# TensorE's signals moved from matmuls to drains behind them

**Profile.** One profiled execution on the slowest core, in us unless ns is written; L12 is line 12 of the kernel. 1 busy time (PEld: TensorE's weight loads), 2 busy tenths in 40 slices (PEclk: granted clock), 3 DMA queues, 4 the chain that ended last, 5 costly groups with the idle time before them and its releaser, 6 DMA issues.

```text
span 2206.4 us, 37413 instructions
## 1 busy us (share of the span) xinstructions
PE 1895.5 (86%) x9234; PEld 1557.5 (71%) x9234; DVE 1470.4 (67%) x3208; ACT 1312.2 (59%) x2691; POOL 1639.5 (74%) x1689
## 2 busy tenths in 40 slices
PE   5988888888888888888878899899898889899897
PEld 4767667767667666666667777777777777777776
DVE  5565665565665665665656777777777777777776
ACT  5766666666666666665545555565555555565553
POOL 7777777777777777777477777777777777777773
PEclk9999999999999999999989999999999999999998
DMA  8999998999998999998677777777777778777772
GB/s 257 343 318 298 311 301 290 314 307 300 302 299 295 328 306 310 306 299 291 211 225 212 209 231 222 220 221 226 223 224 221 230 215 231 220 215 221 222 221 80
DMA packets 347353, 566.93 MB, mean 257 GB/s; under 512 B 48105, under 2 KB 213605, under 8 KB 347285
## 3 DMA queue, kind: packets, MB, share of 16 engines
q1 hardware_dynamic: 267098, 347.29, 49.9%
q0 software_dynamic: 79824, 218.08, 31.9%
q10 hardware_dynamic: 362, 0.85, 0.1%
HBM read 499.54 MB, written 66.49 MB: 257 GB/s over the span
## 4 chain that ended last, share of the span: by engine, by line
POOL 56%; issue 19%; DMA 10%; PE 9%; DVE 3%; ACT 2%; DVEq 0%; ACTq 0%; POOLq 0%
POOL m_all L564 56%; DMA m_all<-y_scratch,src_u 6%; DMA m_all<-in_x,src_p 3%; PE bank L999 3%; PE bank L1024 2%; DVE bank L1319 1%; PE bank L1055 1%; PE bank L896 1%; DMA win_i<-in_dst 1%; PE bank L969 1%; ACT m_all L739 0%; DVE m_all L1307 0%; PE bank L1072 0%; PE bank L948 0%; PE bank L981 0%
## 5 line engine op out<-in xcount | busy, mean ns | idle before, releaser
L564 POOL DMA_INDIRECT m_all<-y_scratch,src_u x831 | 814.2, 980 | 259.4 <-issue 239.4
L564 POOL DMA_INDIRECT m_all<-in_x,src_p x816 | 801.3, 982 | 248.8 <-issue 242.7
L999 PE MATMUL bank<-m_all,sel 128*128 128x257 f32 x1664 | 461.8, 401 | 148.7 <-ACT m_all L739 146.9
L1055 PE MATMUL bank<-w1m_sb,e_all 128*128 128x256 f32 x2076 | 525.7, 394 | 0.6 <-issue 0.6
L1307 DVE TENSOR_TENSOR m_all<-bank,m_all 128x512 f32<-128x512 f32 x416 | 285.3, 690 | 296.1 <-DMA m_all<-in_x,src_p 254.7
L999 PEld LDWEIGHTS bank<-m_all,sel 128*128 128x128 f32 x1664 | 303.2, 194 | 249.9 <-ACT m_all L739 132.1
L774 ACT ACTIVATE m_hi<-bank 128x512 fp32r<-128x512 f32 x416 | 248.1, 596 | 379.5 <-DVE bank L1319 378.3
L739 ACT ACTIVATE m_all<-m_all 128x512 f32<-128x512 f32 x416 | 262.0, 630 | 353.5 <-DVE m_all L1307 352.0
L1319 DVE TENSOR_TENSOR bank<-bank,m_all 128x512 f32<-128x512 f32 x416 | 290.1, 697 | 247.8 <-DMA m_all<-y_scratch,src_u 213.3
L1055 PEld LDWEIGHTS bank<-w1m_sb,e_all 128*128 128x128 f32 x2076 | 389.3, 198 | 46.1 <-issue 1.3
L1072 PE MATMUL bank<-m_lo,sel 128*128 128x256 f32 x831 | 267.0, 344 | 117.6 <-DVE m_lo L1325 116.7
(11 more groups left out here) (176 smaller groups left out, 1977.5 us busy)
## 6 DMA issues: line engine op xcount, KB each, us to landing
e_all<-in_edge SPq DMA_DIRECT2D x416, 256.0 KB, 5.2
e_all<-in_edgeT SPq DMA_DIRECT2D x208, 256.0 KB, 4.0
ez<-in_edgeT SPq DMA_DIRECT2D x104, 384.0 KB, 5.0
z_scratch<-zc SPq DMA_DIRECT2D x104, 384.0 KB, 6.4
e_all<-z_scratch SPq DMA_DIRECT2D x104, 256.0 KB, 4.0
e_all<-in_edgeT SPq DMA_DIRECT2D x104, 128.0 KB
e_all<-z_scratch SPq DMA_DIRECT2D x104, 128.0 KB
m_all<-y_scratch,src_u POOLq DMA_INDIRECT x831, 3.7
```

The lines of the kernel that those rows point to most:

```text
L564: pool.indirect_dma_start(out=m_sb[n % ROUND][:, t, :], out_offset=None, in_=table, in_offset=bass.IndirectOffsetOnAxis(ap=sources(g, u), ...
L999: return pe.matmul(psum[:, 0:D + 1], selection[:, u, :].bitcast(F32), m_all[:, slot, u % 2, 0:D + 1], start=(u == 0), stop=(u == TILES - 1 ...
L1055: last = pe.matmul(z_bank(s)[:, t * D:(t + 1) * D], eT_sb[s % ERING][:, k, t * P:(t + 1) * P], w1m_sb[:, k, :], start=(k == 0), stop=(k == ...
```

**Starting point.**

| quantity | value |
|---|---|
| median of 3 runs | 2207.81 us (2204.1 to 2212.18) |
| profiled execution, its own time | 2208.27 us |
| its span | 2206.4 us |
| PE (matmul) busy | 1895.5 us, 86% |
| POOL busy | 1639.5 us, 74% |
| DVE busy | 1470.4 us, 67% |
| ACT busy | 1312.2 us, 59% |
| chain that ended last | POOL 56%, issue 19%, DMA 10%, PE 9% |
| mean granted TensorE clock | 0.967 |

**Reference program.**

```python
msg = jax.nn.relu(x[src] + edge_attr)                       # layer 0
agg = jax.ops.segment_sum(msg, dst, num_segments=x.shape[0])
h = x + (x + agg)
f = _bn(h, ...); f = gelu(f @ W1.T + b1); f = f @ W2.T + b2
x = _layernorm(x + _bn(h + f, ...))

h = gelu((x[src] + edge_attr) @ W1m + b1m)                  # layer 1
agg = segment_sum(h @ W2m + b2m, dst) / max(deg, 1)
u = gelu(agg @ W1u + b1u) @ W2u + b2u
x = _layernorm(x + layernorm(x + u, gamma, beta))
```

**Change tried.** Every place in the ordinary path where the last matmul or transpose of a stage carried a semaphore increment now ends that stage with a drain of TensorE that carries it. This concerns the node stages (z1, z2, uT, x1T, y, v0, v1, w), the products, the sums' signals and the turned sums of the last groups. The order of the matmuls, their operands, the semaphores and the values waited for stay as they were. The start of the kernel, the fused weights and the general path keep their signals on matmuls. The core of the diff; the other node stages are changed in the same way:

```diff
@@ node_a @@
-                    dense(node_bank(c, 0), w1T_sb, tiles_a(c).f, span(c)[1]).then_inc(a_z1, 1)
+                    dense(node_bank(c, 0), w1T_sb, tiles_a(c).f, span(c)[1])
+                    pe.drain().then_inc(a_z1, 1)
...
@@ node_b @@
-                            last = pe.matmul(psum, bmu_hi[:, m], t.some[:, 0:w], start=False, stop=True)
-                        last.then_inc(made, 1)
+                            pe.matmul(psum, bmu_hi[:, m], t.some[:, 0:w], start=False, stop=True)
+                        pe.drain().then_inc(made, 1)
...
@@ product @@
                     for k in range(KD):
-                        last = pe.matmul(z_bank(s)[:, t * D:(t + 1) * D], eT_sb[s % ERING][:, k, t * P:(t + 1) * P],
+                        pe.matmul(z_bank(s)[:, t * D:(t + 1) * D], eT_sb[s % ERING][:, k, t * P:(t + 1) * P],
                                          w1m_sb[:, k, :], start=(k == 0), stop=(k == KD - 1))
-                last.then_inc(z_made, 1)
+                pe.drain().then_inc(z_made, 1)
...
@@ sums_split @@
                 if j == 3:
-                    last.then_inc(pair_summed, PAIRS)
+                    pe.drain().then_inc(pair_summed, PAIRS)
...
@@ first_pass @@
-                    last = sums(i, s)
+                    sums(i, s)
                     if j == 1 and (not known(i) or PER_ROUND * i + q > 0):
-                        last = turn_group(0, *before)
+                        turn_group(0, *before)
                     if j % 2:
-                        last.then_inc(pair_summed, 2)
+                        pe.drain().then_inc(pair_summed, 2)
                 if known(i) and i * ROUND + s == M:
-                    turn_group(0, *before).then_inc(sum_turned, 1)
+                    turn_group(0, *before)
+                    pe.drain().then_inc(sum_turned, 1)
```

More of the change, by code:

```diff
@@ L912, in node_a @@
                         pe.wait_ge(w_kept, KD + 3)
-                    dense(node_bank(c, 0), w1T_sb, tiles_a(c).f, span(c)[1]).then_inc(a_z1, 1)
+                    dense(node_bank(c, 0), w1T_sb, tiles_a(c).f, span(c)[1])
+                    pe.drain().then_inc(a_z1, 1)
                 for c in due_a("z2", i, s):
                     pe.wait_ge(a_g, c + 1)
-                    dense(node_bank(c, 0), w2T_sb, tiles_a(c).g, span(c)[1]).then_inc(a_z2, 1)
+                    dense(node_bank(c, 0), w2T_sb, tiles_a(c).g, span(c)[1])
+                    pe.drain().then_inc(a_z2, 1)
                 for c in due_a("uT", i, s):
@@ L928, in node_a @@
                         for k in range(KD):
-                            last = pe.transpose(node_bank(c, 1)[0:rows, b * D + k * P:b * D + (k + 1) * P],
+                            pe.transpose(node_bank(c, 1)[0:rows, b * D + k * P:b * D + (k + 1) * P],
                                                 tiles_a(c).u[:, k, b * rows:(b + 1) * rows], ident[:])
-                    last.then_inc(a_uT, 1)
+                    pe.drain().then_inc(a_uT, 1)
                 for c in due_a("x1T", i, s):
@@ L939, in node_a @@
                         for k in range(KD):
-                            last = pe.transpose(node_bank(c, 1)[:, k * CHUNK + b * rows:k * CHUNK + (b + 1) * rows],
+                            pe.transpose(node_bank(c, 1)[:, k * CHUNK + b * rows:k * CHUNK + (b + 1) * rows],
                                                 tiles_a(c).x1[0:rows, b, k * P:(k + 1) * P], ident[0:rows, 0:rows])
-                    last.then_inc(a_x1T, 1)
+                    pe.drain().then_inc(a_x1T, 1)
                 for b in range(BLK):
@@ L947, in node_a @@
                         for k in range(KD):
-                            last = pe.matmul(node_bank(c, 1)[0:rows, b * D:(b + 1) * D],
+                            pe.matmul(node_bank(c, 1)[0:rows, b * D:(b + 1) * D],
                                              tiles_a(c).x1T[:, k, b * rows:(b + 1) * rows],
@@ L951, in node_a @@
                         if b == blocks - 1:
-                            last.then_inc(a_y, 1)
+                            pe.drain().then_inc(a_y, 1)
             def node_b(i, s):
@@ L980, in node_b @@
                         for k in range(KH):
-                            last = pe.matmul(w_bank(c)[0:rows, b * D:(b + 1) * D],
+                            pe.matmul(w_bank(c)[0:rows, b * D:(b + 1) * D],
                                              tiles_b(c).g2[:, k // KD, k % KD, b * rows:(b + 1) * rows],
@@ L984, in node_b @@
                         if b == blocks - 1:
-                            last.then_inc(b_w, 1)
+                            pe.drain().then_inc(b_w, 1)
             def turn_sums(psum, sums, degrees):
@@ L1036, in sums @@
                 for u in (2 * j, 2 * j + 1):
-                    last = tile_sums(bank[q % 2], sel[q % 2], s, u)
-                return last
+                    tile_sums(bank[q % 2], sel[q % 2], s, u)
             def turn_group(first, i, q):
@@ L1045, in turn_group @@
                     pe.wait_ge(acc_done, h)
-                return turn_sums(bank[2 if first else q % 2], sum_n[q % 2], first == 0)
+                turn_sums(bank[2 if first else q % 2], sum_n[q % 2], first == 0)
             def product(i, s, taken):
@@ L1071, in sums_split @@
                     for part in (m_lo, m_hi):
-                        last = pe.matmul(bank[q % 2][:, 0:D], sel[q % 2][:, u, :], part[s % ZBANKS][:, t * D:(t + 1) * D],
+                        pe.matmul(bank[q % 2][:, 0:D], sel[q % 2][:, u, :], part[s % ZBANKS][:, t * D:(t + 1) * D],
                                          start=(u == 2 * j + tile_of(i, s) and j == 0 and part is m_lo), stop=(u == TILES - 1 and part is m_hi),
@@ L1109, in second_pass @@
                 if last_group(TURNS, i, s):
-                    turn_group(G, *last_group(TURNS, i, s)).then_inc(sum_turned, 1)
+                    turn_group(G, *last_group(TURNS, i, s))
+                    pe.drain().then_inc(sum_turned, 1)
                 node_b(i, s)
```

**Predicted.** GpSimd's gathers were taken as the bound, about 2,120 of 2,208 us; 11 us of drains exposed in the second pass and near 2 us at start, change of passes and end, less overlap, were taken as 10 us: 2,218 us, range 2,204 to 2,250.

**Outcome.** The kernel now needs 3.4% more time.

| | before | after |
|---|---|---|
| median of 8 runs | 2205.23 us (2201.72 to 2212.18) | 2282.39 us (2277.59 to 2286.75) |
| ratio | | 1.0345 (95% interval 1.0326 to 1.0364) |
| span of the profiled execution | 2206.4 us | 2283.0 us |
| first gather of the second pass | 1102.26 us | 1102.24 us |
| from there to the end | 1104.1 us | 1180.8 us |

What follows compares the result with a forecast made beforehand.

Steps and rivals of the forecast that it cites:

- GpSimd's gathers set the pace: Both passes: gathers take about 1.29 us each, 10.3 us a group of four steps, about 2,120 of 2,208 us.
- the question is TensorE's slack: Both passes: whether TensorE stays below the gathers' pace, with 1.56 us idle a group in the first, 1.07 in the second.
- the first pass would hide its drains: First pass: 3.25 drains a group at 0.3 us need 1.0 us, which fits in 1.56 us of TensorE's idle time.
- 2 us on the drains at the start, the change of passes and the end together: Outside the steady passes: perhaps ten drains on the path, near 2 us, less what overlaps.
- a drain costs 0.2 to 0.4 us, and a quarter of them nothing: Each TensorE drain: 0.2 to 0.4 us, less where it would have waited for data anyway; a quarter taken as free.
- the lost overlap of the matmuls: Behind a signalling group of matmuls: a drain must wait for the overlap with the next work, 0.36 us.
- the weights' load: Behind each drain: the next weights, 198 ns, can no longer be loaded underneath the running matmuls.
- 1.07 us in a group: Second pass: 4.75 x 0.75 x 0.3 us of drains a group, all the idle time that TensorE has.
- it costs no gap: TensorE today: a signal on a matmul costs no gap; next work starts before the four matmuls' modelled 1.03 us end.
- 2,245 us for 0.4 us a drain: Whole kernel: at 0.4 us a drain the time would be near 2,245 us.
- no change: Rival, whole kernel: drains cost only 0.1 to 0.2 us, gathers hide all but the end, 2,209 us; within 0.3%: 0.45.

**Why the prediction was right in its direction and wrong in its size.**

**The main cause.** In the second pass each drain stops TensorE, for some 0.3 to 0.6 us in the places read, and 4.75 drains in a group of four steps take more than the idle time that TensorE had. It becomes the slowest engine: in 400 us it waited 41.1 us for VectorE's data before, and 2.6 us after. A group takes 11.00 us instead of the 10.24 us that the gathers set. 0.76 us over 104 groups is 79 us; the median rose by 77. With the signals put back on the matmuls and bare drains left behind them the kernel took 2282.9 us, so it is the stop and not the later signal.

**That GpSimd's gathers set the pace and that the question is TensorE's slack: right.** With all drains kept and the high half of the messages left out of the sums, a group took 10.23 us again. The drains of the products alone cost 4 us, those of all other places 16 us (in its trace 7.9 of the 10.4 us lie where the passes change), both together 77: the stops cost little while TensorE had idle time left, 28.8 us of 400 with the drains of the products alone, and further ones showed in the time.

**That the first pass would hide its drains: right for the steady part.** The profiled execution reaches the second pass at 1102.24 us, before at 1102.26. Between the passes, where short node stages follow each other, the stretch without gathers grew from 27.1 to 32.1 us, which somewhat earlier gathers hid in that execution. The prediction had put 2 us on the drains at the start, the change of passes and the end together; the change of passes alone was 5 to 8 us longer in the kernels with drains in their node stages.

**That a drain costs 0.2 to 0.4 us, and a quarter of them nothing: the step that failed.** The estimate named two parts, the lost overlap of the matmuls, 0.36 us, and the weights' load, 0.198 us. They add up to 0.56 us, but it entered 0.2 to 0.4 us, took 0.3 us as the middle and counted a quarter as free, 0.225 us a drain on average, without a number for either discount: 1.07 us in a group, just what was idle. The runs allow a lower bound without any gap being read, as long as the engine times of the parts add: a group with all drains takes 11.00 us; with the products' drains alone it fits in 10.27 us, and with the others alone too. So each of the two parts is worth at least 0.73 us, and the 4.75 drains at least 1.46 us. With the 1.07 us of idle time and the 0.76 us of loss it is about 1.8 us, near 0.39 us a drain on average. The traces, read by the median distance from the last matmul before a drain to the second one behind it, against the kernel before, say no less: 0.48, 0.43 and 0.34 us for the three drains of the products and, from the start of one matmul to the next, 0.56 us for that of the sums, 1.8 us before the nodes' drains are counted.

**The missing term was the sequencer.** In the loop TensorE's stream has register and branch instructions, 699 between 1300 and 2120 us in the kernel before; written out it has none there. Before the change 603 of them started while a matmul ran, and writing TensorE's second pass out changed the time by only 3 us. With the drains it is 224 of 656. At the drain read, the three register instructions at the head of a group start 0.09 and 0.1 us apart behind the last matmul, and in every fourth group the loop's jump back stands there too, with a gap of 0.81 us against 0.40. With TensorE's second pass written out the same drains cost 27 us instead of 77. So about two thirds of the loss hang on the loop, in a kernel at the edge: written out, a group needs 10.42 us, 0.18 us over the gathers' pace, and in the loop 0.76 us. By the same balance a drain cost about 0.26 us written out ((1.07 + 0.18) / 4.75) and 0.39 us in the loop. The 0.13 us between them is a term that the prediction did not have. That its 0.225 us comes near the price without the loop is in part luck, since the parts that it named add up to more than twice that. The trace shows the sequencer held as well: its next instruction starts only 0.12 us after the modelled end of the last matmul before the drain (at the place read in the kernel after, 1510.88 us against 1510.76 us).

**What the matmul's own increment costs.** The forecast that it costs no gap is borne out in the traces: at the median of 84 places in the kernel before, the sums start 0.35 us before the modelled end of a product whose last matmul signals. With the drain the sums start 0.21 us behind that end: the overlap is given away.

**Why the range was too low.** The prediction did name 2,245 us for 0.4 us a drain. It then put the price in the middle, without asking what else the sequencer would have to do behind each stop, and its upper end, 2,250 us, still held the quarter that was free. At 0.39 us and none free, the same sum, 4.75 x 0.39 - 1.07 = 0.78 us a group, or 81 us, comes to the measured loss. The 0.39 is itself worked out from that loss, so this shows no more than that the price was the term that was off. The direction was given as 0.49 for slower against 0.45 for no change, hardly more than even.

**What to carry to other kernels.**

Let the last matmul carry the signal; in this kernel a drain on TensorE was paid for in engine time, not in signal latency. Before adding a stop to an engine that isn't the bound, divide its idle time by the number of stops in the same unit of work, enter every part of the price that you named, and price the stop with everything behind it, the loop's register instructions and waits included (here 0.39 us a drain in the loop and 0.26 us written out, by the balance above). When the parts of a change are measured alone, their times needn't add up: 4 and 16 us made 77 here, since in the second pass each part alone still fitted into the slack.

**What the runs showed of the hardware.**

A drain on TensorE in the loop of the second pass cost 0.34 to 0.56 us from matmul to matmul: at the median 0.48, 0.43 and 0.34 us for the three of the products and 0.56 us for that of the sums. In front of the sums the loop took 0.13 us more than the same drains written out (0.21 against 0.08 us behind a product, at the median) to 0.19 us more (0.27 against 0.08 us from the sequencer's first instruction to the weights' load, at the drain of the sums read). Where no drain stood in front of them, in the kernel before, 603 of 699 register and branch instructions of the loop started while a matmul ran. Writing out TensorE's second pass, 104 groups without a loop, cost only 1.0015 (1.0003 to 1.0027) by itself. And the granted clock of TensorE between the passes, from 1090 to 1100 us, was 1.00, 0.85 and 0.76 in three executions of nearly the same work (the kernel after, the kernel before, and the one with drains on all but the products). It fell with and without drains; what decides on it, and what it costs there, was not tried.
